# A cross-attention and fp8 feed-forward kernel: wider input rows, up weights in one bf16 pass, a multiplication moved to GpSimd, new orders

## The edit

x, the up weights, the down weights and the transposed x are laid out so that a partition's share of a load lies in one piece; `wqk` and the first half of the context become one load, `head`; a pair of chunks of up weights is one load instead of two. The order of the loads is new. The number of warm-up calls is 24.

The up half of the up and gate weights keeps its fp8 values: it is transposed without its scales (an f32 transpose and a bf16 matmul that takes off the grid), stored in bf16 as `w_up`, and `ups` is four bf16 matmuls against `qxT_bf`, a bf16 copy of `qxT` that GpSimd makes. The scales are spread over all partitions by six small matmuls and put on SiLU's output by GpSimd (`scale_act`); `hidden` waits for that. The gate half is as it was.

ScalarE scales x (`scale_x`), and tiles 0, 3, 6 and 7 of t (`scale_t`); the grid of these is added and taken off on TensorE, by one more bf16 matmul per piece. GpSimd subtracts no more for t and the down weights; the down weights are turned in two halves per row block in `bank_s`, with the grid taken off on TensorE. All five lists have a new order.

```diff
-WARM_UP = 6
-SCALED_BY_ACT = ()
-SUMMED = (0, 1, 2, 3, 4, 5, 6, 7)
-SUBTRACTED = (1, 3, 5)
+WARM_UP = 24
+SCALED_BY_ACT = (0, 3, 6, 7)
+SUMMED = (1, 2, 4, 5)
...
+            def load_head():
+                sp.dma_start(head_sb[:, :], head).then_inc(head_in, 16)
...
             def load_up(p):
-
-                for k in (2 * p, 2 * p + 1):
-                    sp.dma_start(wup_sb[:, k].rearrange("p a n -> p (a n)"), w_gate_up[chunk(k), :])\
-                        .then_inc(wup_in[p], 16)
+                pair = slice(2 * p, 2 * p + 2)
+                sp.dma_start(wup_sb[:, pair], w_gate_up[:, pair]).then_inc(wup_in[p], 16)
...
             load_up(0)
             load_up(1)
-            load_ctx(0)
+            load_head()
+            load_down()
+            load_ctx()
+            load_x(1)
+            load_x(2)
+            load_x(0)
+            load_up(2)
             load_idx()
-            load_wqk()
...
-                nc.gpsimd.tensor_tensor(q_w[:, k], sum_w[:, k], grid_w[:, k], ALU.subtract).then_inc(q_w_done, 1)
+                nc.gpsimd.tensor_tensor(q_w[:, k, 0], sum_w[:, k, 0], grid_w[:, k, 0], ALU.subtract).then_inc(q_w_done, 1)
...
+            def copy_qxT(b):
+
+                pool.wait_ge(qxT_evac, b + 1)
+                nc.gpsimd.tensor_copy(qxT_bf[:, b], qxT[:, b]).then_inc(qxT_bf_done, 1)
+
+            def scale_act(i):
+
+                pool.wait_ge(silu_done, i + 1)
+                if i == 0:
+                    pool.wait_ge(up_scale_evac, 2)
+                nc.gpsimd.tensor_tensor(act_g[:, i % NT], act_g[:, i % NT], up_scale[:, :], ALU.mult)\
+                    .then_inc(act_scaled, 1)
...
+            def scale_x(b):
+
+                act.wait_ge(s_x_done, b + 1)
+                for j in range(LT):
+                    i = LT * b + j
+                    last = nc.scalar.activation(sum_x[:, b, j], xc2[:, b, j], ACT.Copy, scale=s_x[:, i:i + 1])
+                last.then_inc(scaled_x, 1)
...
-                nc.scalar.activation(w_hi[:, :, :, cols].bitcast(F32R), wuT_ps[k % 2][:, :, :, P - fresh[k]:], ACT.Copy)\
+                nc.scalar.activation(w_up[:, :, cols], wuT_ps[k % 2][:, :, 1, P - fresh[k]:], ACT.Copy)
+                nc.scalar.activation(w_hi[:, :, :, cols].bitcast(F32R), wuT_ps[k % 2][:, :, 0:1, P - fresh[k]:], ACT.Copy)\
...
                 dve.wait_ge(up_ready, i + 1)
-                dve.wait_ge(silu_done, i + 1)
+                dve.wait_ge(act_scaled, i + 1)
...
+                        nc.tensor.matmul(to, grid_x[:, b, j, of], identb[:, :], start=False, stop=False)
                         last = nc.tensor.matmul(to, grid_x[:, b, j, of], negidentb[:, :], start=False, stop=True)
...
+                        if a == 0:
+                            nc.tensor.matmul(wuT_ps[k % 2][:, c, a], q_w[:, k, a, c * P:(c + 1) * P],
+                                             diag_w[:, k, a], start=True, stop=True)
+                        else:
+                            nc.tensor.matmul(wuT_ps[k % 2][:, c, a], sum_w[:, k, a, c * P:(c + 1) * P], ident[:, :],
+                                             start=True, stop=False, is_transpose=True)
+                            last = nc.tensor.matmul(wuT_ps[k % 2][:, c, a], grid_w[:, k, a, c * P:(c + 1) * P],
+                                                    negidentb[:, :], start=False, stop=True)
...
+            def up_product(i):
+                b, j = i // LT, i % LT
+                for h in range(2):
+                    for c in range(NC):
+                        last = nc.tensor.matmul(up_ps[:, h, 0:IH], qxT_bf[:, b, c, j * P:(j + 1) * P],
+                                                w_up[:, c, h * IH:(h + 1) * IH], start=(c == 0), stop=(c == NC - 1))
+                return last
...
             def ups(i):
-                pe.wait_ge(qxT_evac, i // LT + 1)
+                pe.wait_ge(qxT_bf_done, i // LT + 1)
```

More of the change, by code:

```diff
@@ L31, in build @@
     T = B * LT
+    HEAD = head.shape[1] - B // 2 * N
     KC = -(-I // P)
@@ L625, in _ @@
-            centre_x1(2)
-            evac_up(5)
-            evac_qxT(0)
-            abs_x(1)
-            silu(0)
+            evac_up_scale(1)
+            evac_up(4)
+            evac_qxT(0)
+            evac_up(5)
+            abs_x(1)
+            evac_down(0, 0)
+            scale_x(1)
+            silu(0)
+            evac_qxT(1)
+            evac_down(0, 1)
+            silu(1)
+            centre_x1(2)
+            evac_down(1, 0)
+            evac_attT(3)
+            silu(2)
+            evac_down(1, 1)
@@ L749, in grids_x @@
                 dve.wait_ge(abs_x_done, b + 1)
-                step(grid(grid_x[:, b], BIG), ("grid_x", b))
-            def sums_x(b):
-                after(("grid_x", b))
-                for j in range(LT):
-                    i = LT * b + j
-                    last = add_grid(sum_x[:, b, j], xc2[:, b, j], s_x[:, i:i + 1], grid_x[:, b, j])
-                last.then_inc(sum_x_done, 1)
+                grid(grid_x[:, b], BIG).then_inc(grid_x_done, 1)
             def peak_of_up(p):
                 pair = slice(2 * p, 2 * p + 2)
-                dve.wait_ge(wup_in[p], 32)
+                dve.wait_ge(wup_in[p], 16)
                 nc.vector.tensor_reduce(peak_w[:, pair], wup_sb[:, pair], AX_X, ALU.max,
@@ L920, in _ @@
-            grids_up(5)
-            residual(2)
-            split_up(3)
+            bn_aggr2(1)
             sums_up(5)
             grids_x(0)
-            bn_aggr2(1)
+            bn_aggr1(2)
+            bn_aggr1(3)
+            split_up(3)
+            peak_of_x(1)
+            sum_down(0)
+            reciprocal_x(1)
+            scales_x(1)
+            split_up(4)
+            split_up(5)
+            residual(2)
+            grids_x(1)
+            grid_down(1)
+            sum_down(1)
@@ L1134, in gates, with spread_up @@
                 product(i, gate_ps, 0).then_inc(gate_ready, 1)
+            def spread_up(h):
+                pe.wait_ge(peak_w_done, KP)
+                if h:
+                    pe.wait_ge(up_scale_evac, h)
+                else:
+                    pe.wait_ge(consts_ready, 1)
+                    pe.wait_ge(exp_done, B)
+                for k in (range(0, HALF_CHUNKS) if h == 0 else range(HALF_CHUNKS, KC)):
+                    last = nc.tensor.matmul(bank_s[:, 0, (k % HALF_CHUNKS) * P:(k % HALF_CHUNKS + 1) * P],
+                                            peak_w[:, k, 1:2].to_broadcast([P, P]), ident[:, :], start=True, stop=True)
+                last.then_inc(up_spread, 1)
+            def up_product(i):
[5 more added lines that the diff above has]
+                return last
             def ups(i):
-                pe.wait_ge(qxT_evac, i // LT + 1)
+                pe.wait_ge(qxT_bf_done, i // LT + 1)
                 if i:
```

512 lines of the change are left out of this document (252 added, 260 removed).

## The program it belongs to

```
query = ctx @ Wq.T + bq;  key = ctx @ Wk.T + bk
attention = softmax(query @ key.T)
x = x + layernorm(x) @ attention.T
```

```
qx = fp8(xr / scale_x)                     # per token
g = qx @ fp8(w_gate rows).T * scales;  u = qx @ fp8(w_up rows).T * scales
t = silu(g) * u                            # permuted columns
qt = fp8(t / scale_t)                      # per token
x = x + qt @ fp8(w_down rows).T * scales
```

## Where the time went without the edit

| | us |
|---|---|
| median of 3 runs (83.37 to 84.73) | 84.64 |
| the profiled execution | 82.9 |
| its span, from first to last instruction | 81.1 |
| TensorE matmul busy | 67.0 (83%) |
| VectorE busy | 66.2 (82%) |
| ScalarE busy | 49.9 (62%) |
| GpSimd busy | 46.3 (57%) |

### Profiler output for the unedited kernel

The page is one execution under the profiler, slowest core; times in us unless marked ns, Lnnn a source line. Parts: engine busy times, 40 slices in busy tenths (PEclk is TensorE's granted clock), DMA queues, the critical chain, the costliest instruction groups (busy, mean ns, idle before and its releaser), DMA issues.

```text
span 81.1 us, 1406 instructions
## 1 busy us (share of the span) xinstructions
PE 67.0 (83%) x436; PEld 55.0 (68%) x436; DVE 66.2 (82%) x171; ACT 49.9 (62%) x95; POOL 46.3 (57%) x77
## 2 busy tenths in 40 slices
PE   4902959989979999694766999999999999989940
PEld 4802308377878897673756999999979798747720
DVE  1078984999999999859997689999989997988260
ACT  6017144999388887979529934955959167653400
POOL 5024648198949995541888788050624954456530
PEclk9999999999999999999999999999999999999998
DMA  1989999900000000000001110151000201003213
GB/s 43 310 299 332 356 379 397 364 12 0 0 4 0 12 0 0 0 0 0 32 0 36 32 65 8 28 133 49 0 0 0 69 19 50 0 4 126 68 65 129
DMA packets 5303, 6.94 MB, mean 86 GB/s; under 512 B 720, under 2 KB 3664, under 8 KB 5296
## 3 DMA queue, kind: packets, MB, share of 16 engines
q1 hardware_dynamic: 5104, 6.49, 23.2%
q0 software_dynamic: 192, 0.36, 1.4%
HBM read 5.44 MB, written 1.41 MB: 85 GB/s over the span
## 4 chain that ended last, share of the span: by engine, by line
PE 58%; DVE 12%; ACT 10%; DMA 5%; POOL 4%; issue 4%; SPq 3%; POOLq 0%; ACTq 0%
PE gate_ps L1122 12%; PE up_ps L1122 11%; PE tT_ps L1150 5%; DMA wqk_sb<-wqk_dram 5%; PE bank_s L1183 5%; PE tT_ps L1057 4%; PE up_ps L1102 4%; PE tT_ps L1012 3%; PE gate_ps L1029 2%; PE tT_ps L1018 2%; PE tT_ps L1153 2%; SPq L248 2%; ACT tT L584 2%; DVE sum_w L731 2%; DVE peak_d L787 2%
## 5 line engine op out<-in xcount | busy, mean ns | idle before, releaser
L1122 PE MATMUL gate_ps<-w_hi,qxT 128*128 128x352 f32 x32 | 10.8, 339 | 2.1 <-ACT act_g L561 1.4
L1122 PE MATMUL up_ps<-w_hi,qxT 128*128 128x352 f32 x32 | 10.5, 331 | 0.0
L1122 PE MATMUL up_ps<-w_lo,qxT 128*128 128x352 f32 x32 | 10.3, 323 | 0.0
L1122 PE MATMUL gate_ps<-w_lo,qxT 128*128 128x352 f32 x32 | 10.3, 322 | 0.0
L414 POOL TENSOR_TENSOR x_sb<-y_sb,x 128x256 f32<-128x256 f32 x7 | 5.8, 833 | 6.7 <-DVE y_sb L857 6.7
L383 POOL TENSOR_TENSOR sum_w<-sum_w,grid_w 128x512 f32<-128x512 f32 x6 | 7.0, 1173 | 3.9 <-DVE sum_w L731 3.9
L561 ACT ACTIVATE act_g<-gate_ps,rowscale 128x704 f32<-128x704 f32 x8 | 6.8, 847 | 4.0 <-PE gate_ps L1122 2.2
L822 DVE TENSOR_TENSOR t_sb<-up_ps,act_g 128x704 f32<-128x704 f32 x8 | 7.1, 887 | 2.5 <-PE up_ps L1122 2.0
L584 ACT ACTIVATE tT<-tT_ps 128x768 bf16<-128x768 f32 (+1 forms) x7 | 5.7, 810 | 5.5 <-PE tT_ps L1153 4.9
L335 POOL DMA_INDIRECT wd_scatter<-wdT,idx_sb x6 | 6.3, 1046 | 4.1 <-ACT wdT L538 2.9
L1057 PE MATMUL tT_ps<-attT,xT 128*128 128x256 f32 x32 | 7.8, 386 | 0.8 <-ACT attT L501 0.8
(11 more groups left out here) (106 smaller groups left out, 186.3 us busy)
## 6 DMA issues: line engine op xcount, KB each, us to landing
wup_sb<-w_gate_up_dram SPq DMA_DIRECT2D x6, 256.0 KB, 3.9
x_sb<-x_dram SPq DMA_DIRECT2D x4, 256.0 KB, 5.6
xT<-x_t_dram SPq DMA_DIRECT2D x2, 512.0 KB, 7.7
out_dram<-x_sb SPq DMA_DIRECT2D x8, 128.0 KB, 1.7
wdn_sb<-w_down_dram SPq DMA_DIRECT2D x1, 704.0 KB, 6.4
ctx_sb<-ctx_t_dram SPq DMA_DIRECT2D x2, 256.0 KB, 4.7
wdnT<-wd_scatter SPq DMA_DIRECT2D x6, 64.0 KB, 1.9
wqk_sb<-wqk_dram SPq DMA_DIRECT2D x1, 129.0 KB, 4.0
```

The costliest lines, as they stand in the source:

```text
L1122: last = nc.tensor.matmul(ps[:, h, 0:IH], qxT[:, b, c, j * P:(j + 1) * P].bitcast(F32R), w[:, c, a, h * IH:(h + 1) * IH].bitcast(F32R), st ...
```

## Expected

The prediction saw a half bound by VectorE's list and a half by TensorE's. It summed -5.9, +7.4 on the way to hidden(3) and -3.6 to 2.1 us off: 84.64 to 82.5 us, range 80.2 to 85.6.

## On the chip

Faster: a run takes 4.0% less time than it did.

The changed kernel takes 79.80 us in the median of ten runs (79.07 to 80.55), the kernel before 84.69 beside it (82.63 to 85.31): 4.9 us. The comparison that sets undisturbed executions against each other gives a ratio of 0.960 (0.954 to 0.966), since the times of before fall into two groups, near 83 and near 85, for a reason that the first experiment shows, and only the lower one counts there. In profiled executions it is 82.9 against 80.0, spans of 81.1 and 78.2. So there are two gains to explain: 2.9 us between two executions of the lower kind, where 2.1 was forecast, and 2.0 more that only the medians show.

The account below looks back on a forecast made before the run.

Parts of the forecast that it names:

- The start: TensorE's warm-up and projections: ten of 24 calls at the lower level, warm-up ending at 9.3, first scores at 12.8.
- The rival in which the warm-up never lifts the clock: At the start: all 24 calls at 0.49 us, ending at 12.8, for a median of 86.7 us; chance 0.10.
- The wider rows buy nothing: Loads at the start: the head lands about when its parts did, 0.3 us for 0.06 MB more; loads wait for the warm-up.
- The VectorE half: VectorE's list ahead of the first x: 5.9 us of work leaves it, first turned x at 31.6 instead of 37.5.
- To hidden(3): First turned x to hidden(3): six scatters delay the multiplication it needs; it starts at 54.3, 1.5 us later than before.
- The tail: From hidden(3)'s end to the span's end, priced by TensorE's list: 23.8 us, where it took 27.4 before.
- The 0.8 taken from the old lists: In the tail's sum: old lists, added up alike, end 0.8 us before their record, so 0.8 is added to 22.6.
- the 0.4 of rounding: At the span's end: 78.6 us rounded up to 79.0 for hand-overs the middle stage is short of.
- its difference is then taken off the median: Last step: the 2.1 us found in the 82.9 us profiled execution is subtracted from the 84.64 median, giving 82.5.
- GpSimd as the bound: GpSimd's list becomes the bound; at 2.0 us a multiplication 1.9 us is added, 84.4 us, no change; chance 0.25.
- The larger gain: Scatters hide in GpSimd's waits and TensorE's saved 5.2 us stays on the path from 39 on: 79.4 us; chance 0.10.

Follow-up runs that it names:

- the first experiment: The kernel before, unedited, profiled once more in an execution of 84.47 us: median 84.50 us (83.25 to 85.07).
- experiment 12: The kernel before with 14 warm-up calls instead of 6: 82.45 us (82.18 to 82.94).
- Experiment 9: The changed kernel with both sums and the second grid of the down weights put back ahead of the first x's grid on VectorE: 84.36 us (81.66 to 84.68).
- experiment 6: The changed kernel with GpSimd's multiplication of SiLU's output cut to one column, up scale left out of the result: 78.23 us (77.57 to 78.88).
- experiment 8: The changed kernel with the last three scatters moved behind the fourth multiplication on GpSimd: 80.96 us (80.65 to 81.28).
- experiment 2: The kernel before with 24 warm-up calls instead of 6, nothing else changed: 82.54 us (81.79 to 83.15) beside 84.73.
- experiment 7: The changed kernel with a further 128x352 product on GpSimd ahead of every multiplication, result unchanged: 84.79 us (84.63 to 85.71).
- experiment 5: The changed kernel with every ups pass run twice over, eight bf16 matmuls instead of four: 84.01 us (83.05 to 84.56).
- experiment 10: The changed kernel with all eight multiplications on VectorE instead of GpSimd: 82.83 us (82.27 to 83.80).
- experiment 11: The changed kernel with 14 warm-up calls and only the fourth multiplication moved to VectorE: 78.33 us (78.08 to 78.77).

## Afterwards

### Why the prediction was right, and where it was wrong

The median of 79.80 lies 2.7 us under the forecast of 82.5 and 0.4 under the range of 80.2 to 85.6. The steps inside the profiled execution fared better than the number.

**The start.** "Ends at 9.3": 9.04. By 7.98 us for 24 calls about nine ran at the lower level, not ten. The first scores came at 12.32, forecast 12.8. The rival in which the warm-up never lifts the clock fell. The head, priced 0.3 later than its parts had been, lands 0.5 to 1.3 earlier (experiment 12); the 1.47 MB beside 1.41 were in two units, by the page's KB they are 1.44 and 1.41. "The wider rows buy nothing" holds with 24 calls only, where the warm-up hides the earlier landing. Ten calls fewer give some 0.95 us in the changed kernel and 0.1 in the kernel before; how much of that is the rows and how much the order of the loads was not parted.

**The VectorE half.** 5.9 us of work off the list were forecast, first x at 31.6; it came at 30.88, 6.6 earlier. The mechanism was right, and so was the term for the work: up to the first turned x VectorE is busy 24.27 us for 30.13 before, 5.9 less. The other 0.7 is idle time, 6.6 us for 7.35, which the sum left as it was; a wait of 1.17 us for ScalarE just ahead of the first x's grid is gone. Experiment 9 shows the mechanism, and a loss that the prediction did not have: after waiting there, TensorE also lost its clock in the profiled execution.

**To hidden(3).** The six scatters in a row, hidden(3) waiting for the fourth multiplication and the size were right: the stretch between the third and fourth multiplication took 8.4 us (43.19 to 51.55), forecast 8.8; hidden(3) at 53.34, forecast 54.3, early by the 0.7 of the first x and 0.2 more. What the prediction did not see is that TensorE's list fills this stretch as well: its records cover all 22.46 us from the first turned x to hidden(3). So GpSimd's row of work is not alone on the path, and taking work off it brought 1.6 us (experiment 6) or none (experiment 8). A multiplication took 1.70, forecast 1.6 with bounds 1.45 and 2.0.

**The tail.** 24.0 us from hidden(3)'s end, forecast 23.8. Turned tiles 4 to 7 start 2.2 to 2.5 apart (64.87, 67.15, 69.38, 71.92), forecast 2.2 to 2.6. That the total came so close is in part luck: the terms add up to 22.6, and 1.1 of the missing 1.4 us lie ahead of the turn of tile 4, where the sum had 9.6 and the trace 10.6. The 0.8 taken from the old lists and the 0.4 of rounding happened to cover it.

So the sum was 79.0 for a span that measured 78.2, nearly all of the 0.8 from the first x.

**The step that failed** is the last: "its difference is then taken off the median". It took the median for the profiled execution plus 1.74 us that stay. They do not stay: experiment 1 shows that they are scores and projections at the lower level, and experiment 2 that the warm-up alone takes 2.2 us off the median while it takes nothing off the faster execution. The prediction's own figure for a profiled execution, 80.8, would have been the better one for the median, since the longer warm-up takes the spread of before away. The trace had a hint: the range of the three runs, 1.36 us, is wide, and the start of the earlier trace rows is at the lower level.

**The rivals.** GpSimd as the bound was nearer than the forecast has it: at 1.70 us it costs 1.6 us in all (experiment 6), and 0.94 us more per tile costs 5.0 (experiment 7), 0.67 us at the end per microsecond added; the rival's 1.9 us for eight times 0.4 was 0.6. The larger gain's number, 79.4, is close to what was measured, but its mechanism is not: the scatters do not hide, as the 2.24 us of wait show. The 79.80 is made of the faster start, the earlier first x (experiment 9) and the shorter ups passes, without which it would be some 4 us more (experiment 5).

### What to carry to other kernels

When the times of a kernel fall into groups, find out which group the profile is from before taking a difference off the median; a change at the start may remove a group altogether. Where three lists are nearly full, work is not free on any of them: each microsecond added to one cost 0.7 to 0.9 at the end here (experiments 5 and 7, and the shortest execution of 9), and a wait that was moved reappeared at the next product (experiment 8). Of work on a slow engine, moving the whole kind to the faster one cost 3.0 us (experiment 10); moving the one piece that the faster engine waited for removed the wait and cost nothing (experiment 11), though its gain of 0.5 us is at the edge of what could be read.

### What the runs showed of the hardware

**GpSimd and VectorE can hold each other up.** VectorE's group of the grids of t, first before and then after:

```profile
L728 DVE TENSOR_SCALAR grid_t<-grid_t,s_t 128x704 bf16<-128x704 bf16 x8 | 3.2, 404 | 0.0
```

```profile
L769 DVE TENSOR_SCALAR grid_t<-grid_t,s_t 128x704 bf16<-128x704 bf16 x8 | 5.1, 639 | 0.2 <-ACT grid_t L599 0.2
```

Four of them in VectorE's timeline after:

```profile
49.35 0.40 DVE L769 TENSOR_SCALAR grid_t<-grid_t,s_t 128x704 bf16<-128x704 bf16 x1 [0.15 <-ACT grid_t L599]
...
57.30 0.91 DVE L769 TENSOR_SCALAR grid_t<-grid_t,s_t 128x704 bf16<-128x704 bf16 x1
60.50 0.82 DVE L769 TENSOR_SCALAR grid_t<-grid_t,s_t 128x704 bf16<-128x704 bf16 x1
62.04 1.44 DVE L769 TENSOR_SCALAR grid_t<-grid_t,s_t 128x704 bf16<-128x704 bf16 x1
```

and GpSimd after:

```profile
56.32 1.68 POOL L402 TENSOR_TENSOR act_g<-act_g,up_scale 128x704 f32<-128x704 f32 x1
...
60.39 0.72 POOL L414 TENSOR_TENSOR x_sb<-y_sb,x 128x256 f32<-128x256 f32 x1
...
61.60 1.68 POOL L402 TENSOR_TENSOR act_g<-act_g,up_scale 128x704 f32<-128x704 f32 x1
...
63.95 1.37 POOL L414 TENSOR_TENSOR x_sb<-y_sb,x 128x256 f32<-128x256 f32 x1 [0.43 <-DVE y_sb L892]
66.23 1.43 POOL L414 TENSOR_TENSOR x_sb<-y_sb,x 128x256 f32<-128x256 f32 x1 [0.91 <-DVE y_sb L892]
```

The first ran beside scatters and took its 0.40. Each of the other three ends about 0.2 us after the GpSimd operation that had started before it (58.21 after 58.00, 61.32 after 61.11, 63.48 after 63.28), whatever its own length; the products keep their 1.68. The Trainium skill (SBUF — State Buffer, SBUF: two separate sides) says that the pair of ports which the two engines share is held by one instruction to its end while the other waits, where VectorE's instruction is in a two-port mode or has two SBUF inputs. The trace agrees with the waiting; which mode the grids are in no run here shows.

The prediction looked for this in GpSimd's durations, and two of its additions do show it: they take 1.37 and 1.43 us beside 0.72, and each started just after a sum of VectorE (63.79 and 66.13), which kept its 0.94. But the multiplications stay at 1.68 to 1.75, and the larger part is on VectorE's side, 1.9 us over the eight grids.

**TensorE's level.** At the start the granted clock is shown as 1.00 at either level, from 7 to 12 us in the kernel before too, where a projection takes 2.08 us against 1.02 later; only durations tell there. In experiment 9 the fall in mid-kernel is shown, 0.57 behind a standstill of 2.59 us; an execution of the same kernel with a mean clock of 0.995 says that it does not come each time.
